# Low parts of two token groups on VectorE, and a second-layer projection ordered by head groups

**Profile.** How to read it: one execution, slowest core, us unless ns; L and a number is a source line. 1 busy time by engine, 2 the same in 40 slices (tenths; PEclk the granted TensorE clock), 3 DMA queues, 4 the chain that set the end, 5 groups by cost and what they waited for, 6 DMA issues and landing times. The chain is left out here.

```text
span 1320.3 us, 18196 instructions
## 1 busy us (share of the span) xinstructions
PE 1229.5 (93%) x5912; PEld 856.3 (65%) x5912; DVE 812.1 (62%) x1718; ACT 586.3 (44%) x1089; POOL 491.6 (37%) x351
## 2 busy tenths in 40 slices
PE   6999999999999999999999887999998869999887
PEld 5866888888888788888888542333332347778665
DVE  6577764444444444444446687887889486976465
ACT  2322443333333433333333534677777553443553
POOL 3101345555555555555556331111112143354000
PEclk9999979999999999999999996999999999999899
DMA  4010153443333444333331342222221310110001
GB/s 157 16 47 1 66 143 112 111 111 111 111 104 92 112 112 111 111 110 109 108 106 29 104 153 88 66 65 67 66 66 23 103 37 13 48 48 13 1 16 49
DMA packets 49420, 102.73 MB, mean 78 GB/s; under 512 B 8516, under 2 KB 21700, under 8 KB 49356
## 3 DMA queue, kind: packets, MB, share of 16 engines
q1 hardware_dynamic: 49228, 101.81, 27.5%
q10 hardware_dynamic: 128, 0.13, 0.0%
HBM read 88.59 MB, written 8.93 MB: 74 GB/s over the span
## 5 line engine op out<-in xcount | busy, mean ns | idle before, releaser
L479 DVE TENSOR_TENSOR q_t<-q_t,ps 128x512 f32<-128x512 f32 x132 | 90.6, 687 | 229.0 <-ACT q_t L420 226.6
L527 POOL TENSOR_TENSOR d_w_lo<-raw,d_w_hi 128x768 fp32r<-128x768 f32 x66 | 122.5, 1856 | 239.0 <-ACT d_w_hi L391 239.0
L537 POOL TENSOR_TENSOR wqkv<-q_t,v_tok 128x512 f32<-128x512 f32 x132 | 200.2, 1530 | 29.2 <-DVE q_t L479 18.6
L1596 DVE CUSTOM_DVE_ANT_0 masked<-ps,causal 128x128 f32<-128x128 f32 (+7 forms) x256 | 181.8, 755 | 40.9 <-PE ps L1417 40.1
L471 DVE TENSOR_TENSOR wqkv_lo<-wqkv,wqkv_hi 128x512 fp32r<-128x512 f32 x132 | 156.0, 1182 | 67.0 <-ACT wqkv_hi L397 67.0
L313 PE MATMUL ps<-h_hi,d_w_hi 128*128 128x512 f32 x528 | 166.6, 396 | 2.4 <-DVE q_t L479 1.0
L313 PE MATMUL ps<-h_lo,d_w_hi 128*128 128x512 f32 x528 | 165.6, 394 | 0.0
L313 PE MATMUL ps<-h_hi,d_w_lo 128*128 128x512 f32 x528 | 165.6, 394 | 0.0
L391 ACT CAST d_w_hi<-raw 128x768 fp32r<-128x768 f32 x66 | 55.0, 833 | 194.0 <-PE ps L326 192.9
L1576 ACT ACTIVATE xn<-ps 128x512 f32<-128x512 f32 (+3 forms) x256 | 116.2, 514 | 53.1 <-PE ps L1437 51.3
L313 PEld LDWEIGHTS ps<-h_hi,d_w_hi 128*128 128x128 f32 x528 | 98.7, 188 | 26.4 <-POOL d_w_lo L527 2.5
(11 more groups left out here) (257 smaller groups left out, 2136.6 us busy)
## 6 DMA issues: line engine op xcount, KB each, us to landing
v_tok<-router_weights_t SPq DMA_DIRECT2D x132, 256.0 KB, 3.9
raw<-in_moe SPq DMA_DIRECT2D x66, 384.0 KB, 4.2
qk<-qk_parts SPq DMA_DIRECT2D x72, 128.0 KB, 2.7
qk_parts<-parts SPq DMA_DIRECT2D x16, 384.0 KB, 2.7
raw<-in_mlp SPq DMA_DIRECT2D x16, 384.0 KB, 3.1
h_t<-qk_parts SPq DMA_DIRECT2D x24, 128.0 KB, 2.6
x_tok<-in_x SPq DMA_DIRECT2D x4, 512.0 KB, 8.4
out_x<-x_tok SPq DMA_DIRECT2D x8, 256.0 KB, 2.2
```

Source lines behind the costliest of these rows:

```text
L479: nc.vector.tensor_tensor(prod[:, s % 3, :], sg[:, s % 3, :], ps[:, 2 * (s % 2) + 1, :], ALU.mult).then_inc(s_t, 1)
L527: nc.gpsimd.tensor_tensor(w_lo[:, slot, :], raw[:, slot, :], w_hi[:, slot, :].bitcast(F32), ALU.subtract).then_inc(s_wlo, 1)
L537: nc.gpsimd.tensor_tensor(inter[:, s % 3, :], prod[:, s % 3, :], wbc[:, s // 2, (s % 2) * GW:(s % 2 + 1) * GW], ALU.mult).then_inc(s_int, 1)
L1596: nc.vector.tensor_tensor_reduce(masked[:, at % 2, 0:k], ps[:, bank:bank + (k + GW - 1) // GW, :] .rearrange("p a n -> p (a n)")[:, 0:k], ...
```

**Timings so far.**

| what | measured |
|---|---|
| median of 3 runs | 1322.28 us (1321.22 to 1324.27) |
| profiled execution, its span | 1322.0 us, 1320.3 us |
| TensorE busy | 1229.5 us (93%) |
| VectorE, ScalarE, GpSimd busy | 812.1, 586.3, 491.6 us |
| four normalising operations of VectorE (L133), merged block, groups 0, 1, 2, 3 | 1.67, 3.74, 5.30, 6.02 us |
| GpSimd's low part of h, group 0 (L164), from 1061.25 us | 2.34 us |
| three fills on VectorE (L1633, L1635), from 752.10 us | 3.47 us each |
| one fill on GpSimd (L1383) | 3.51 us |
| VectorE on 128x512 f32, tensor_scalar (L197) and scalar_tensor_tensor (L198) | 0.43 and 0.69 us |

**Reference program.**

```python
h = _layernorm(x, axis=-1) * (1 + ca) + sa
x = x + ga * attention(h)          # second layer: 16 heads of 16 columns
h = _layernorm(x, axis=-1) * (1 + cb) + sb
x = x + gb * ffn(h)                # second layer: MLP of 1024 columns plus chosen experts
...
q = (x @ W_query).reshape(b, n, NUM_HEADS, HEAD_DIM).transpose(0, 2, 1, 3)
...
scores = jnp.einsum('bhqd,bhkd->bhqk', q, k)
scores = jnp.where(causal, -jnp.inf, scores)
attn = jax.nn.softmax(scores / jnp.sqrt(jnp.float32(HEAD_DIM)), axis=-1)
ctx = jnp.einsum('bhqk,bhkd->bhqd', attn, v)
```

**Modification.** The normalising operation of all layers becomes tensor_scalar with two scalars per partition. The second-layer projections are taken in the order sequence, half of the heads, group, q or k; the first loads of heads follow four products instead of eight. The values of the last group are projected around the first row maxima, those of the group before use other PSUM banks, and the fills go to GpSimd, one of them after each of two masks. In the merged block, the low parts of groups 0 and 1 go to VectorE, and GpSimd's third subtraction of weights waits for all normalised rows.

```diff
@@ ln_rows
-                last = nc.vector.scalar_tensor_tensor(xn[:, t, :], x_tok[:, t, :], mv[:, t, 0:1],
-                                                      rstd[:, t:t + 1].to_broadcast([P, D]), ALU.subtract, ALU.mult)
+                last = nc.vector.tensor_scalar(xn[:, t, :], x_tok[:, t, :], mv[:, t, 0:1], rstd[:, t:t + 1],
+                                               ALU.subtract, ALU.mult)
...
+            def projected(j):
+                b, n = divmod(j, 4 * GB)
+                m, n = divmod(n, 2 * GB)
+                return b * GB + n // 2, n % 2, m
...
-            v_bank = lambda t: ps[:, 6 + (t % 4) // 2, (t % 2) * D:(t % 2 + 1) * D]\
-                .rearrange("p (h d) -> p h d", h=HEADS)
+            v_bank = lambda t: ps[:, 6 + (t % 4) // 2 if t < NT // BATCH else 2 + (t % TB) // 2,
+                                  (t % 2) * D:(t % 2 + 1) * D].rearrange("p (h d) -> p h d", h=HEADS)
@@ SyncE, second attention
-                            g, w, m = j // 4, (j // 2) % 2, j % 2
+                            g, w, m = projected(j)
                             b, col = g // GB, (g % GB) * GW
+                            if j == 4:
+                                for i in range(4):
+                                    sp.wait_ge(s_sts[i], 16)
+                                load_qk(sp, 0)
                             if j == 8:
-                                for i in range(4):
-                                    sp.wait_ge(s_sts[i], 16 * 2)
-                                load_qk(sp, 0)
-                            if j == 12:
                                 load_qk(sp, 1)
...
                         rows(0)
+                        sp.wait_ge(s_vp, NT // 2)
+                        for i in range(4):
+                            sp.wait_ge(s_sts[i], 16 * 2)
                         load_qk(sp, 2)
@@ GpSimd, second attention
+                            if j == 7:
+                                nc.gpsimd.memset(vs[:, :, :, HD:], 1.0).then_inc(s_ones, 1)
+                            if j == 11:
+                                pool.wait_ge(s_p3, j + 1)
+                                nc.gpsimd.memset(ks[0][KR:KM, :, :], 1.0).then_inc(s_ones, 1)
+                                pool.wait_ge(s_ones, 2)
+                        pool.wait_ge(s_vp, NT // 2)
                         pool.wait_ge(s_proj, NJ)
                         pool.wait_ge(s_p3, NJ)
-                        nc.gpsimd.memset(ks[2][KR:KM, :, :], 1.0).then_inc(s_fill, 1)
-                        pool.wait_ge(s_fill, 1)
...
+                                if v == 0 and n in diagonal[2:4]:
+                                    other = 1 + diagonal[2:4].index(n)
+                                    pool.wait_ge(s_msk, diagonal.index(n) + 1)
+                                    nc.gpsimd.memset(ks[other][KR:KM, :, :], 1.0).then_inc(s_fill, 1)
+                                    pool.wait_ge(s_fill, other)
@@ TensorE, second attention
-                                pe.wait_ge(s_v, NT)
+                                pe.wait_ge(s_v, NT // BATCH)
...
+                            if s == 2:
+                                pe.wait_ge(s_v, NT)
+                            if s in (STEPS, 2 * STEPS):
+                                pe.wait_ge(s_fill, s // STEPS)
...
-                            if k == 0 and g:
+                            if k == 0 and 8 <= j < 10:
+                                pe.wait_ge(s_v, NT // BATCH + 2 * (j - 8) + 2)
+                            elif k == 0 and j >= 4:
                                 pe.wait_ge(s_rest, j - 3)
...
+                        def valued_late(p, banked):
+                            pe.wait_ge(s_rest, banked)
+                            for i in range(2):
+                                t = NT // BATCH + 2 * p + i
+                                for k in range(KC):
+                                    last = nc.tensor.matmul(ps[:, 2 + p, i * D:(i + 1) * D],
+                                                            h_t[:, k, t * P:(t + 1) * P], wqkv1[:, 2, k, :],
+                                                            start=k == 0, stop=k == KC - 1)
+                            last.then_inc(s_vp, 1)
...
-                        for g in range(NG):
+                        for g in range(GB):
                             valued(g)
+                        for p in range(2):
+                            valued_late(p, 5 + p)
                         done = ahead
                         for n, e in enumerate(entries[0:ahead]):
+                            if n == place[0, HQ * TB]:
+                                valued_late(2, 8 + 7)
                             max_item(*e)
+                            if n == place[0, HQ * TB]:
+                                valued_late(3, 8 + 8)
@@ ScalarE, second attention
-                        for g in range(NG):
+                        for g in range(NG - 1):
                             values_out(g)
                         split(2)
                         split(3)
+                        values_out(NG - 1)
@@ VectorE, second attention
-                        nc.vector.memset(vs[:, :, :, HD:], 1.0).then_inc(s_ones, 1)
-                        for s in range(2):
-                            nc.vector.memset(ks[s][KR:KM, :, :], 1.0).then_inc(s_ones, 1)
@@ VectorE, merged block
+                    def low(g):
+                        cols = slice(g * GW, (g + 1) * GW)
+                        dve.wait_ge(s_hhi, g + 1)
+                        nc.vector.tensor_tensor(h_lo[:, :, cols], h_t[:, :, cols], h_hi[:, :, cols].bitcast(F32),
+                                                ALU.subtract).then_inc(s_low, 1)
...
                         ln_rows(dve, 1, s_ln, 3)
+                        low(0)
                         dve.wait_ge(s_last[1], STORED)
                         normed(GB + 1, link, (1,)).then_inc(s_cn, 1)
                         statistics(2)
+                        low(1)
                         ln_rows(dve, 2, s_ln, 3)
@@ GpSimd, merged block
                     ln_pool(pool, 3, (0,))
                     weights_lo(1, 0)
-                    ln_pool(pool, 3, (1,))
-                    low(0)
-                    ln_pool(pool, 3, (2,))
-                    low(1)
+                    ln_pool(pool, 3, (1, 2))
                     weights_lo(2, 1)
                     ln_pool(pool, 3, (3,))
+                    pool.wait_ge(s_ln, NG)
                     weights_lo(3, 2)
```

More of the change, by code:

```diff
@@ L1430, in st_tile @@
                                 pe.wait_ge(s_rest, NJ)
-                                pe.wait_ge(s_ones, 3)
-                            if s == 2 * STEPS:
-                                pe.wait_ge(s_fill, 1)
+                                pe.wait_ge(s_ones, 2)
+                            if s == 2:
+                                pe.wait_ge(s_v, NT)
+                            if s in (STEPS, 2 * STEPS):
+                                pe.wait_ge(s_fill, s // STEPS)
                             if s >= 3:
@@ L1466, in product @@
                         def product(j, k):
-                            g, w, m = j // 4, (j // 2) % 2, j % 2
-                            if k == 0 and g and j % 4 == 0:
+                            g, w, m = projected(j)
+                            if k == 0 and g and j % 2 == 0:
                                 pe.wait_ge(s_h, g)
-                            if k == 0 and g:
+                            if k == 0 and 8 <= j < 10:
+                                pe.wait_ge(s_v, NT // BATCH + 2 * (j - 8) + 2)
+                            elif k == 0 and j >= 4:
                                 pe.wait_ge(s_rest, j - 3)
```

**Estimate beforehand.** TensorE, 93% busy, was taken to bound the kernel, so only its waits could be won back: 8.5 + 4.9 + 0.5 = 13.9 us off 1322.3 us gives 1308.4 us; predicted 1308.5 us, range 1304 to 1315.

**After the run.** Faster: a run takes 1.3% less time than it did.

The changed kernel takes 1305.55 us, the median of 4 runs (1304.41 to 1308.57), against 1323.28 us for the kernel before, run beside it (1321.22 to 1324.49). The ratio is 0.9873 with a 95% interval of 0.9852 to 0.9893: 17.7 us less, where 13.9 us less had been forecast.

The account below looks back on a forecast made before the run.

Parts of the forecast that it names:

- 8.5 us in the merged block: Second layer's merged block: TensorE's waits for normalised rows shrink once GpSimd no longer blocks groups 1 and 3; about 8.5 us.
- 4.9 us in the second attention: Second layer's attention: last value group moves into two gaps around the row maxima, 3.5 us; wait for heads goes, 1.4 us.
- 0.5 us from shorter normalising at the start: Start of the kernel: shorter normalising with the tensor_scalar form gains 0.5 us.
- GpSimd holds VectorE: Merged block: group 1's normalising takes 3.74 us against 1.67 us for group 0; the rest was read as blocking by GpSimd.
- worst case: tensor_scalar blocked by GpSimd as before, gain lost, and fills between masks delay value products: 1329 us; slower given 0.03.
- The other half of that worst case: Second attention: the two 3.5 us GpSimd fills between masks hold up the products with the values.
- The first unit: Merged block: the first gate_up starts about 2.8 us earlier.
- the second was to start about 4 us sooner: Merged block: about 4 us gained by the second gate_up, as group 2 may still meet GpSimd's weight subtraction.
- almost wholly: Merged block: TensorE's 4.60 us wait, the last of three before transposes, goes almost wholly.

**Why the prediction was right, and where a size was off.**

The forecast was 13.9 us less: 8.5 us in the merged block, 4.9 us in the second attention and 0.5 us from shorter normalising at the start. Measured were 17.7 us by the medians and 16.9 us between the two profiles, by which the terms are judged here: 10.55 us in the merged block, 4.8 us in the second attention, a loss of 0.3 us ahead of it, and 1.8 us in a stretch that the forecast did not name.

**The main cause.** Most of the gain, 10.55 of the 16.9 us between the two profiles, comes from the merged block of the second layer's attention output and MLP, and there from GpSimd being quiet while VectorE normalises. Before, four normalising operations took 1.67 us where GpSimd was idle, and 3.74, 5.30 and 6.02 us where one, two and three operations of GpSimd ran beside them; TensorE waited 3.54, 3.02 and 4.60 us for the results. The last of these groups, with GpSimd's operations beside it, in the timeline of the kernel before:

```profile
1084.78 1.84 POOL L527 TENSOR_TENSOR i_w_lo<-raw,i_w_hi 128x768 fp32r<-128x768 f32 x1
1084.93 6.02 DVE L133 SCALAR_TENSOR_TENSOR xn<-x_tok,mv,rstd 128x256 f32<-128x256 f32 x4
1086.57 1.23 POOL L2026 CAST de_hi<-de_t 128x1024 fp32r<-128x1024 f32 x1
1087.76 2.52 POOL L164 TENSOR_TENSOR h_lo<-h_t,h_hi 128x1024 fp32r<-128x1024 f32 x1
```

With three waits added on GpSimd to the old kernel, and no work moved, all groups fell to 1.67 us and the kernel took 1310.70 us instead of 1321.98 us. With the change's own wait on GpSimd taken out of the changed kernel, the last group went back to 5.64 us and the kernel from 1305.55 to 1310.93 us.

**"GpSimd holds VectorE" was right, and what counts is when GpSimd works, not which engine does the work.** The forecast read the excess over 1.67 us as blocking, and that is shown. Moving the two low parts to VectorE is one way to end it, and costs VectorE 1.22 us each (1.3 us had been estimated); leaving them on GpSimd, behind the normalised rows, gained 11.3 us, against 10.2 us for the merged block's part of the change alone, with intervals that overlap. That VectorE and GpSimd exclude each other is also what the Trainium skill states, in the page "SBUF — State Buffer", section "Who interferes with whom": they share one pair of ports as an exclusive lock, and a VectorE instruction with two SBUF inputs contends with a GpSimd instruction that reads SBUF. The trace agrees on the contention: 3.74 against 1.67 us for the two-input form beside an operation of GpSimd that reads SBUF; that a port is what they share, no run here shows.

**The new form is held as well, which the forecast had as its worst case, but this cost little.** In that case tensor_scalar is blocked like the old form, the gain is lost, and the kernel takes 1329 us. That the form is blocked is so: with the new form alone, groups 1 to 3 took 3.39, 4.89 and 5.63 us, and the front of the merged block (from its first product to the routing scores) shrank by only 1.4 us, from 57.27 us. But the gain did not hang on the form: in the changed kernel GpSimd is quiet beside groups 0, 1 and 3, and only group 2 is held (2.86 us), which leaves TensorE a wait of 1.50 us. In the old kernel with the three waits that wait is gone; whether one more wait on GpSimd would win it in the changed kernel was not tried. The other half of that worst case, the fills between two masks, shows no wait of TensorE: the fills ran from 807.18 to 810.69 us and from 811.45 to 814.96 us, and among TensorE's waits from 797 to 830 us there is none for GpSimd.

**The size of the merged block's gain was off: 8.5 us forecast, 10.55 us measured.** The first unit was to start 2.8 us sooner and started 2.4 us sooner, counted from the block's first product; the second was to start about 4 us sooner and started 4.45 us sooner. The larger part of what was missing is behind the last wait. The forecast gave that wait back "almost wholly", 4.60 us, but left out that TensorE ran slowly after it. Before, from the last transposes to the next query, by the view of busy time by stretch (after the stretch: its length, busy time of TensorE, its weight loads, VectorE, ScalarE and GpSimd with their instructions, granted clock, DMA share and GB/s):

```profile
1091.00:1097.90 6.90, 6.89 (x24) 5.07 (x25) 1.75 (x3) 2.79 (x4) 2.02 (x1) 0.77 0.00 0
```

and after:

```profile
1077.45:1082.87 5.42, 5.42 (x25) 3.96 (x26) 2.77 (x3) 4.75 (x8) 5.39 (x3) 1.00 0.22 73
```

The same work took 6.90 us after the wait, at a granted clock of 0.77 (1.2 GHz for nearly half of the stretch), and 5.42 us at 1.00 (2.4 GHz) without a wait: 1.5 us on top of the wait. The run without the change's own wait on GpSimd bears this out: there TensorE waited 4.27 us before the last transposes, and the work from them to the routing scores took 9.66 us at 0.82 instead of 7.97 us at 1.00.

**The attention's term, 4.9 us, was right in sum, which is in part luck: two errors cancel.** The forecast let the values of the last group vanish in two gaps around the row maxima, and the wait for the heads go. To the start of the merged block the profiles give 4.8 us (timed alone, 1.3 to 5.8 us). The maxima started 5.1 us sooner. But the half of those values that was put into the gap before the maxima's transposition took 3.38 us instead of some 1.8 us: TensorE had had waits between the maxima just before, and its granted clock in these products was 0.55 on average, so nearly all of them ran at 1.2 GHz. So the exponentials' products came 4.0 us sooner. The other 0.8 us came back afterwards: TensorE ran the first 28 us from there at 0.94 instead of 0.78, after waits of 1.25 us instead of 2.04 and 2.79 us. With the values of the last group put back ahead of the maxima, the kernel took 1309.13 us instead of 1305.55 us.

**The term for the start, 0.5 us, is not borne out in size.** The normalising is shorter there too (1.38 against 1.67 us), but up to the end of the first layer TensorE waits for it only once, 0.6 us with the old form and 0.3 us with the new one in all eight profiles. The first layer's last flush came at 729.31 us against 729.01 us; over the eight profiles it lies between 727.75 and 730.23 us with the new form and between 729.01 and 731.32 us with the old one. These ranges overlap, so the profiles neither show a gain of half a microsecond nor exclude it.

**What the sum did not hold: 1.8 us behind the routing scores.** Nothing is changed there but what lies ahead. Aligned instruction by instruction, the two timelines keep a distance of 15.1 us until 1234 us, and then open to 16.7 us within 3.5 us, where the experts begin and TensorE leaves a wait of 2.8 us that both have; its granted clock in the 24 us behind that wait was 0.79 before and 0.86 after. This tail took 219.82 us in the one profile of before. It is 1.0 to 1.8 us shorter in the profiles with only one part of the change, whichever part it is, but only 0.4 us shorter in the changed kernel with the values of the last group ahead of the maxima. So nothing shows that the change brought it: it differs between single profiles, with the clock behind that wait. What decides how long the lower clock lasts there was not tried, and stays open. Without these 1.8 us the two profiles would be 15.1 us apart, nearer to the 13.9 us forecast.

**What to carry to other kernels.**

When four equal instructions of VectorE take 1.67 us in one place and 3.7 to 6.0 us in another, lay GpSimd's timeline beside them before making the instruction cheaper or moving work: here three waits that only postponed GpSimd's work gained 11.3 us, and in the stretch concerned the cheaper instruction alone gained 1.4 us. A wait on TensorE's path can also have a price behind it, in the clock at which the next work runs (1.5 us behind a wait of 4.60 us here). Work moved into a gap has to be costed at the clock that is granted there (3.38 us here, not 1.8).

**What the runs showed of the hardware that was not expected.**

The tensor_scalar form with two scalars per partition took 1.38 us per four of 256 columns against 1.67 us, a saving of 17%; 0.3 us for one had been estimated from a tensor_scalar with constants that took 0.43 us for 512 columns, and the 1.38 us are 0.345 us for each of the four. It is held by GpSimd as the two-input form is: 5.64 us for four beside three operations of GpSimd.
